# A graph network's lists of runs, built at the end of the messages' program instead of among the region sums

**Profile.** The page is one execution under the profiler, slowest core; times in us unless marked ns, Lnnn a source line. Parts: engine busy times, 40 slices in busy tenths (PEclk is TensorE's granted clock), DMA queues, the critical chain, the costliest instruction groups (busy, mean ns, idle before and its releaser), DMA issues. The chain is left out here.

```text
span 3228.6 us, 56931 instructions
## 1 busy us (share of the span) xinstructions
PE 2052.8 (64%) x18002; PEld 1362.7 (42%) x18002; DVE 2510.7 (78%) x4978; ACT 1001.2 (31%) x2286; POOL 2241.3 (69%) x2187
## 2 busy tenths in 40 slices
PE   4655555555555656666666666764795566658886
PEld 3222222222222223333443444443684555547776
DVE  7877777777777777777887778774878999968887
ACT  3222222222222222222222222221577776631001
POOL 2777777777777777777777777775234666658885
PEclk6878788888888788888888888886755877769999
DMA  8544434333333344444444445443665999989997
GB/s 243 165 126 127 126 126 153 96 97 95 95 93 94 96 122 125 131 139 141 132 144 135 141 149 156 147 130 102 197 199 161 360 395 376 378 325 404 391 401 293
DMA packets 237918, 605.83 MB, mean 188 GB/s; under 512 B 86223, under 2 KB 103503, under 8 KB 225079
## 3 DMA queue, kind: packets, MB, share of 16 engines
q1 hardware_dynamic: 163151, 385.88, 37.2%
q0 software_dynamic: 67488, 210.15, 17.5%
q10 hardware_dynamic: 7088, 7.31, 1.0%
HBM read 403.92 MB, written 199.25 MB: 187 GB/s over the span
## 5 line engine op out<-in xcount | busy, mean ns | idle before, releaser
L1418 POOL DMA_INDIRECT region_rows<-x_space,pos x1664 | 1639.9, 985 | 525.9 <-issue 521.3
L1214 PE MATMUL ps_rc<-ident,work 128*128 128x128 f32 x832 | 171.6, 343 | 752.4 <-DVE work L1314 752.4
L1121 ACT CAST x_space<-ps_rc 128x512 bf16<-128x512 f32 x208 | 121.7, 585 | 1453.9 <-PE ps_rc L1214 1453.9
L1214 PEld LDWEIGHTS ps_rc<-ident,work 128*128 128x128 f32 x832 | 111.9, 171 | 927.1 <-issue 927.1
L1303 DVE TENSOR_REDUCE rank<-work 128x8 f32<-128x784 f32 x208 | 323.4, 1555 | 21.4
L1207 PE MATMUL ps_fx<-work,w_wf 128*128 128x512 f32 x416 | 250.9, 687 | 54.3 <-ACT work L1112 52.2
L1319 DVE TENSOR_TENSOR work<-ps_rc,x_space 128x512 f32<-128x512 f32 x208 | 143.9, 692 | 115.3 <-ACT x_space L1121 115.3
L1200 PE MATMUL ps_fx<-work,x_space 128*64 128x512 bf16 x1248 | 228.2, 483 | 0.0
L1177 PE MATMUL ps_th<-x_space,w_wf 128*128 128x512 f32 x416 | 224.4, 623 | 0.0
L1299 DVE TENSOR_TENSOR work<-onehot,ps_rc 128x784 f32<-128x784 bf16 x208 | 201.9, 971 | 7.1
L1283 DVE COPY x_space<-edges_space 128x16 f32 (+1 forms) x208 | 41.8, 201 | 210.4 <-DMA region_rows<-x_space,pos 206.0
(11 more groups left out here) (326 smaller groups left out, 5280.7 us busy)
## 6 DMA issues: line engine op xcount, KB each, us to landing
tmp_space<-key_rows SPq DMA_DIRECT2D x98, 576.0 KB, 12.6
x_space<-rbf SPq DMA_DIRECT2D x104, 512.0 KB, 3.8
tmp_space<-rel_rows SPq DMA_DIRECT2D x104, 512.0 KB
region_rows<-x_space,pos POOLq DMA_INDIRECT x1664
tmp_space<-region_rows SPq DMA_DIRECT2D x48, 441.0 KB, 4.0
tmp_space<-region_rows SPq DMA_DIRECT2D x25, 588.0 KB, 4.9
region_rows<-x_space SPq DMA_DIRECT2D x12, 1176.0 KB, 6.4
tmp_space<-region_rows SPq DMA_DIRECT2D x25, 539.0 KB, 4.5
```

Of the source, the lines that this page charges most:

```text
L1214: last = e.transpose(ps_cnt[:, t * P:(t + 1) * P], product[:, t * P:(t + 1) * P], ident[:, :])
L1418: e.indirect_dma_start(out=region_rows, out_offset=bass.IndirectOffsetOnAxis(ap=pos[j][:, t:t + 1], axis=0), in_=rows_f[j][:, t, :], in_of ...
```

**Starting point.**

- time, median of 3 runs: 3233.64 us (3231.76 to 3238.77)
- the profiled execution: 3230.44 us
- its span in the profile: 3228.6 us
- VectorE busy: 2510.7 us, 78%
- GpSimd busy: 2241.3 us, 69%
- TensorE busy (matmuls): 2052.8 us, 64%
- ScalarE busy: 1001.2 us, 31%
- scatters (L1418), 1664 of them: 1639.9 us busy, 985 ns each

**Reference program.**

```python
def _L0_gnn_ref(x, i, j, rbf, Wf1, bf1, Wf2, bf2, Wl, bl, gamma, beta):
    Wxh = x @ Wl.T + bl
    h = jax.nn.silu(rbf @ Wf1.T + bf1)
    f_ij = h @ Wf2.T + bf2
    msg = f_ij * Wxh[j]
    agg = jax.ops.segment_sum(msg, i, num_segments=x.shape[0])
    y = x + agg
    mu = jnp.mean(y, axis=-1, keepdims=True)
    var = jnp.var(y, axis=-1, keepdims=True)
    return (y - mu) * jax.lax.rsqrt(var + 1e-05) * gamma + beta

def _L1_gnn_ref(x, edge_index, edge_weight, W1, b1, W2, b2):
    src = edge_index[0]
    dst = edge_index[1]
    msg = x[src] * edge_weight[:, None]
    agg = jax.ops.segment_sum(msg, dst, num_segments=x.shape[0])
    h = agg + x
    h = jax.nn.relu(h @ W1 + b1)
    return h @ W2 + b2

edge_index = jnp.stack([src, dst])
x = _layernorm(x + _L0_gnn_ref(x, src, dst, edge_attr_64, ...))
x = _layernorm(x + _L1_gnn_ref(x, edge_index, edge_weight, ...))
```

**Modification.** The instructions that make the lists up to their entries now follow VectorE's last instruction of `sorted_messages`, with the matmuls that they need on TensorE; the semaphores and tiles that both stages use are set up ahead of both. `within` (the product of the two comparisons) stays in the region sums, now ahead of block 0, and the gathering of the lists, `lists` and `valid_rows` stay at their blocks. The tables `starts`, `pairs` and so on move from `spaces[0]` to `work`, and the comparisons read `ranks` and the ends from PSUM instead of SBUF. The new functions are those of before but for what the diff shows.

```diff
@@ TensorE, end of sorted_messages
                     last.then_inc(rk, 1)
-                    e.matmul(ps_pairs[0:NB, 0:PAIRS], zeros[:, 0:NB], empty, start=False, stop=True).then_inc(s_go, 1)
+                    e.matmul(ps_pairs[0:NB, 0:PAIRS], zeros[:, 0:NB], empty, start=False, stop=True).then_inc(pt, 1)
+                    e.wait_ge(d_, n_pairs)
+                    e.matmul(ps_table[0:NB, 0:NB], by_octet, ident[0:NB, 0:NB], start=True, stop=False)
+                    e.matmul(ps_table[0:NB, 0:NB], late_counts, ident[0:NB, 1:NB + 1], start=False, stop=True).then_inc(pt, 1)
+                    e.wait_ge(d_, n_counts)
+                    e.matmul(ps_rank[0:NB, 0:NB], tri[0:NB, 0:NB], extras_b, start=True, stop=True)
+                    e.matmul(ps_cnt[:, 0:NB], ones[0:NB, :], extras_b, start=True, stop=True).then_inc(pt, 1)
@@ VectorE, end of sorted_messages
+                    def places_of_extras():
+                        e.wait_ge(pt, 3)
+                        step(e.tensor_copy(ranks, ps_rank[0:NB, 0:NB]))
+                        step(e.tensor_reduce(high, ps_cnt[:, 0:NB], AX.X, ALU.max))
+                        step(e.tensor_scalar(near_i[:, :], high, EXTRA + 0.5, None, ALU.is_lt))
+                        step(e.tensor_tensor(ps_ends, ranks, extras, ALU.add))
+                    def from_rank():
+                        step(e.tensor_tensor(chosen, places_, ps_rank[0:NB, 0:NB].unsqueeze(2).broadcast_to([NB, NB, EXTRA]), ALU.is_ge))
+                    def to_end():
+                        step(e.tensor_tensor(not_past, places_, ps_ends.unsqueeze(2).broadcast_to([NB, NB, EXTRA]), ALU.is_lt))
...
+                    step = stepper(e, d_)
+                    pair_counts()
+                    late_pairs()
+                    extra_runs(counts_())
+                    places_of_extras()
+                    from_rank()
+                    to_end()
+                    list_entries()
@@ TensorE, region sums
                     for b in range(NB):
-                        if b == COUNTS - 2:
-                            e.wait_ge(d_, n_pairs)
-                            e.matmul(ps_table[0:NB, 0:NB], by_octet, ident[0:NB, 0:NB], start=True, stop=False)
-                            e.matmul(ps_table[0:NB, 0:NB], late_counts, ident[0:NB, 1:NB + 1], start=False, stop=True).then_inc(pt, 1)
-                        if b == STARTS - 2:
-                            e.wait_ge(d_, n_counts)
-                            e.matmul(ps_rank[0:NB, 0:NB], tri[0:NB, 0:NB], extras_b, start=True, stop=True)
-                            e.matmul(ps_cnt[:, 0:NB], ones[0:NB, :], extras_b, start=True, stop=True).then_inc(tot, 1)
                         if b == LOOKUP:
@@ VectorE, region sums
                     for b in range(NB):
-                        if b == PAIRS_AT:
-                            pair_counts()
-                        if b == LATE_AT:
-                            late_pairs()
-                        if b == COUNTS:
-                            ends = counts()
-                        if b == COUNTS + 2:
-                            extra_runs(ends)
-                        if b == RANKS:
-                            places_of_extras()
-                        if b == RANKS + 4:
-                            from_rank()
-                        if b == RANKS + 10:
-                            to_end()
-                        if b == RANKS + 16:
+                        if b == 0:
                             within()
-                        if b == RANKS + 20:
-                            list_entries()
                         if b == LISTS:
                             lists()
```

More of the change, by code:

```diff
@@ L941, in program @@
         early_ew = tmp_space[:, early_keys_at + EARLY_TILES:early_keys_at + 2 * EARLY_TILES]
+        list_sem = stage_sems(1)
+        LIST_SEMS = 2
+        d_, pt = (list_sem(f"l_{k}") for k in ("d", "pt"))
+        lists_at = S * T * RW // 2
+        mains, others = (spaces[0][0:NB, lists_at + k * 2 * NB:lists_at + (k + 1) * 2 * NB].rearrange("p (c k) -> p c k", k=2)
+                         for k in range(2))
+        chosen, not_past = (a[0:NB, b:b + NB * EXTRA].rearrange("p (c n) -> p c n", n=EXTRA)
+                            for a, b in ((spaces[0], lists_at + 4 * NB), (work, 0)))
+        table = lambda k: work[0:NB, NB * EXTRA + k * NB:NB * EXTRA + (k + 1) * NB]
+        pairs, sum_a, sum_b, starts, extras, ranks, ends_ = (table(k) for k in range(7))
+        extras_b = table(7)[:, 0:NB // 2].bitcast(BF16)
+        by_octet, late_counts = ends_, ranks
+        late = late_space[0:NB, :]
+        late_blocks = chosen.rearrange("p c n -> p (c n)")[:, 0:NB * T].rearrange("p (n t) -> p n t", t=T)
+        ps_table = ps_agg[1]
+        ps_ends = ps_rank[0:NB, NB:2 * NB]
+        n_pairs = 6
+        n_counts = n_pairs + 2 + 2 * (NB - 1).bit_length() + 2 + 1 + LEVELS + 1
+        n_starts = n_counts + 12
+        assert NB * (EXTRA + 8) <= work.shape[1] and lists_at + (4 + EXTRA) * NB <= spaces[0].shape[1]
         def sorted_messages():
@@ L1401, in _, with pair_counts @@
                                                 op0=ALU.is_gt, op1=ALU.mult))
+                    def pair_counts():
+                        e.wait_ge(pt, 1)
+                        step(e.tensor_reduce(by_octet, ps_pairs[0:NB, 0:NB * TQ].rearrange("p (n t) -> p n t", t=TQ), AX.X, ALU.add))
+                        step(e.tensor_scalar(late, ps_pairs[0:NB, NB * TQ:PAIRS], -1.0, None, ALU.add))
+                        step(e.tensor_tensor(late_blocks, block_iota[0:NB, :, :], late[:, None, :].broadcast_to([NB, NB, T]),
+                                             ALU.is_equal))
@@ new lines, in late_pairs, with counts_ @@
+                    def late_pairs():
+                        step(e.tensor_reduce(late_counts, late_blocks, AX.X, ALU.add))
+                        step(e.tensor_tensor(by_octet, by_octet, late_counts, ALU.add))
+                        step(e.tensor_scalar(late_counts, late_counts, -1.0, None, ALU.mult))
+                    def counts_():
+                        e.wait_ge(pt, 2)
+                        step(e.tensor_copy(pairs, ps_table[0:NB, 0:NB]))
+                        step(e.tensor_copy(sum_a, pairs))
+                        a, b, k = sum_a, sum_b, 1
+                        while k < NB:
+                            step(e.tensor_copy(b[:, 0:k], a[:, 0:k]))
+                            step(e.tensor_tensor(b[:, k:NB], a[:, k:NB], a[:, 0:NB - k], ALU.add))
+                            a, b = b, a
+                            k *= 2
+                        return a
@@ new lines, in extra_runs @@
+                    def extra_runs(ends):
+                        step(e.tensor_tensor(starts, ends, pairs, ALU.subtract))
+                        step(e.tensor_scalar(starts, starts, block_row[0:NB, :], None, ALU.add))
+                        step(e.tensor_scalar(extras, pairs, (LEVELS + 1) * RUN + 0.5, 4.0 * EXTRA, ALU.is_gt, ALU.mult))
+                        for k in range(LEVELS):
+                            step(e.scalar_tensor_tensor(out=extras, in0=pairs, scalar=(k + 1) * RUN + 0.5, in1=extras,
+                                                        op0=ALU.is_gt, op1=ALU.add))
+                        step(e.tensor_copy(extras_b, extras))
@@ new lines, in places_of_extras @@
+                    def places_of_extras():
[4 more added lines that the diff above has]
+                        step(e.tensor_tensor(ps_ends, ranks, extras, ALU.add))
+                    places_ = iota[0:NB, None, 0:EXTRA].broadcast_to([NB, NB, EXTRA])
@@ new lines, in from_rank, with list_entries @@
+                    def from_rank():
+                        step(e.tensor_tensor(chosen, places_, ps_rank[0:NB, 0:NB].unsqueeze(2).broadcast_to([NB, NB, EXTRA]), ALU.is_ge))
+                    def to_end():
+                        step(e.tensor_tensor(not_past, places_, ps_ends.unsqueeze(2).broadcast_to([NB, NB, EXTRA]), ALU.is_lt))
+                    def list_entries():
+                        step(e.tensor_copy(mains[:, :, 0], starts))
+                        step(e.tensor_copy(mains[:, :, 1], pairs))
+                        step(e.tensor_scalar(ranks, ranks, -1.0, float(RUN), ALU.add, ALU.mult))
+                        step(e.tensor_tensor(others[:, :, 0], starts, ranks, ALU.subtract))
+                        step(e.tensor_tensor(others[:, :, 1], pairs, ranks, ALU.add))
@@ L1483, in region_sums_and_source_rows @@
         def region_sums_and_source_rows():
-            own = stage_sems(1)
+            own = stage_sems(1, LIST_SEMS)
             R, SUMS = 5, 4
@@ L1495, in region_sums_and_source_rows @@
                 "p (n t) -> p n t", t=later_tiles(b))
[L1496 to L1504, removed]
+            assert 2 * half <= lists_at
             starts_ = list(range(0, NB, 7))
@@ L1514, in region_sums_and_source_rows @@
```

(17 more changed lines are left out.)

**Forecast.** GpSimd's scatters were taken to bound the messages, and TensorE and VectorE alternating the region sums. Gaps of 24.8 us, less 5, gave about 20; less 2 for a later start 18, 17 kept: 3217 us, range 3209 to 3229.

**Outcome.** Run time stayed within half a per cent, down by 0.32%.

The changed kernel takes 3221.39 us (median of 8 runs, 3215.65 to 3226.96) against 3233.32 us of the kernel before (median of 8, 3230.9 to 3238.77): a ratio of 0.9968, 95% interval 0.9955 to 0.9981. On a second chip, where the experiments ran, it was 3235.76 against 3243.75 us, 0.9978 (0.9968 to 0.9988). So the change is worth 8 to 12 us (the two intervals together: 4 to 15 us).

What follows compares the result with a forecast made beforehand.

Steps and rivals of the forecast that it cites:

- the gaps of TensorE: Region sums: with two buffers of places, list instructions pass straight through to TensorE, which waits; gaps summed to 24.8 us.
- the gain in the region sums: Region sums: removing list work closes TensorE's gaps of 24.8 us, of which about 20 us are kept.
- took off 5: Region sums: 5 us deducted, as gaps hold norms' instructions or other waits would meet them, VectorE having little to spare.
- the 20 us: Region sums: about 20 us kept as the gain from moving the list instructions out.
- what does not fit under the scatters: End of messages: 23.5 us of moved work against 23.34 idle, some taken by the passage; region sums begin 2 us later.
- the 23.5 us of the forecast: End of messages: moved groups of 21.9 us plus two trips to TensorE of under 1 us each.
- The product at the head of the region sums: Head of the region sums: costs nothing, as VectorE waited 5.68 us there for the first keys.
- A denser TensorE may be granted less clock: After the 20 - 2 = 18 us gain: 17 us kept, since a denser TensorE may get less clock.
- the range (4 to 24 us less than before): Whole kernel: predicted 3217 us, range 3209 to 3229.

**Why the prediction was right in its direction and in its range, and one term of it was too large.**

The forecast was 3217 us, 16 us less than before; 12 us less came out on one chip and 8 on another.

- **Main cause: VectorE's list instructions no longer delay TensorE in the region sums.** That is worth 20.9 us in the region sums (224.96 to 204.08 us with the gathering of the lists at its old blocks). TensorE's gathering, which the change moved as well, takes 12 of them back. With the two comparisons and their product (3.2 us each on VectorE) put back among the blocks, the gaps of TensorE were back (3.78, 2.96 and 3.33 us), and the region sums took 213.23 us instead of 204.08: 9.2 of 9.6 us are paid. The forecast had said this, by the gaps of TensorE, and it held.
- **The step that failed: the gain in the region sums.** The forecast summed TensorE's gaps to 24.8 us, took off 5, kept 20 and put nothing in their place. The stage gained 8.6 us in the first trace of the changed kernel (224.96 to 216.36 us) and 9.0 in the second. The change moved the gathering too, from blocks 46 to 70 to blocks 2 to 26, and the forecast overlooked that line. The early blocks have eleven tiles, TensorE is the bound there, and the gathering took back what the lists' leaving had given: blocks 0 to 25 took 62.45 us before and 63.35 after. With the gathering alone put back at block 46, they took 52.04 us, the whole stage 204.08, and the kernel 3223.78 us against 3235.76 of the changed and 3243.75 of the kernel before on that chip. The stage then gains 20.9 us. So the 20 us were the right size for the list work; what was missing is a cost of 12 us for the early place. About 9.4 us of it are the gathering (10.9 us in blocks 0 to 25, less 1.5 in blocks 46 to 71), and about 2.5 us `lists` and `valid_rows`, which follow it (4.2 us in blocks 25 to 46, less 1.7 in blocks 71 to 97). The split is an estimate by stretches of blocks, as they were moved together.
- **The end of the messages: what does not fit under the scatters was to cost 2 us.** The passage took 1.0 us longer, 24.54 against 23.51 us from VectorE's last old instruction on, but not for that reason. All of the work fits, with 1 us to spare: with 6.5 us more of it the passage grew by 5.5. GpSimd's program also waits for its scatters to land, and their last packet ends 0.9 us after the last issue. The work was also shorter than the 23.5 us of the forecast, 22.0 us with its two trips to TensorE, since the list entries took 1.3 us instead of 3.0. And the 1.0 us was also there when VectorE ended its lists 6.3 us ahead of GpSimd's last issue. It is GpSimd's last issue that ends 1.0 us later after VectorE's last old instruction (21.9 us instead of 20.9). Of that 0.9 us is there before VectorE's first list instruction: the 17th scatter from the end starts 0.64 us behind the start of the last old instruction, and before the change 0.24 us ahead of it. The 16 steps from there on take 20.34 us instead of 20.19. Why GpSimd stands 0.9 us further back is open.
- **The product at the head of the region sums costs nothing**: so it was, as VectorE still waited 2.81 us for the first keys behind it.
- **A denser TensorE may be granted less clock (1 us).** In blocks 2 to 26 the granted clock was 0.50, against 0.66 to 0.89 before. Density was not the reason: with the gathering elsewhere the engine was just as busy (19.92 of 20 us) and had 0.91. The sums alone hardly feel the clock, 1.93 us a block at 0.50 and 1.91 at 1.00; the gathering does. Where a block with a gather had the full clock in another trace, it took 2.37 us, 0.33 of them for the gather, and otherwise 2.59 us with 0.52. Over 25 blocks that is an estimated 5 us, a part of what the early gathering costs.
- The stages add up: 9.0 us of region sums less 1.0 of passage are the 8.0 us measured on the second chip, and 20.9 less 1.0 are the 20.0 of the kernel with the late gathering. The kernel before was traced on the first chip only, so this agreement has some luck in it. On the first chip 12 us were measured where its traces give 7.6; that lies inside the interval (6 to 15 us), and the runs do not show more.
- There is luck in the total too. The region sums gained less than half of what the sum had for them, and the range (4 to 24 us less than before) was wide enough to take that in.

**What to carry to other kernels.**

Here, work of an engine that ran close to another was paid nearly in full among the blocks (9.2 of 9.6 us), and it was free under a stage that a third engine bounds, up to that engine's end: measure the idle stretch and the work, here 23.3 and 22.0 us. When work is moved, all that depended on it can move too, and each piece wants its own place: the gathering was nearly free where its engine had slack (eight tiles a block) and cost 12 us more, with its followers, when it began where there was none (eleven tiles). Read every constant of a diff before costing it.

**What the runs showed of the hardware that was not expected.**

VectorE and GpSimd hold each other up in some instructions. In the changed kernel the product of two f32 tensors in SBUF (3.16 us) starts when GpSimd copies early keys (all engines, changed kernel; then GpSimd alone in the kernel where the product stands at block 38):

```profile
2232.27 3.91 POOL L1976 COPY edges_space<-tmp_space 128x168 bf16<-128x168 bf16 x2
2232.53 3.16 DVE L1878 TENSOR_TENSOR x_space<-x_space,work 98x2940 f32<-98x2940 f32 x1
```

```profile
2241.92 0.63 POOL L1980 COPY edges_space<-tmp_space 128x168 bf16<-128x168 bf16 x2
```

The same two copies take 3.91 us beside the product and 0.63 us without it; the product itself is not slower (3.21 us among the blocks of the kernel before). The Trainium skill, "GPSIMD Engine Reference", section "Key points", says that GpSimd shares its SBUF interfaces with VectorE and contends with instructions that have two SBUF inputs; the trace agrees. Here it costs nothing, as nobody waits for those keys. The two comparisons that ran beside the scatters read PSUM and SBUF, and each issue still took 0.96 us.

It goes the other way too. In the kernel before, VectorE's places of a block of nine tiles took 0.84 to 0.89 us with GpSimd idle, and up to 1.83 us beside its instructions for the normalizations:

```profile
2332.00 1.39 POOL L1962 TENSOR_TENSOR agg<-agg,x_space 128x448 f32<-128x448 f32 x1
2332.33 1.81 DVE L1907 TENSOR_TENSOR x_space<-edges_space,iota_rep 128x1152 bf16<-128x1152 bf16 x1
...
2335.09 0.88 DVE L1907 TENSOR_TENSOR x_space<-edges_space,iota_rep 128x1152 bf16<-128x1152 bf16 x1
```

The granted clock of TensorE was at its lower level, 1.2 GHz (0.50), nearly throughout where the f32 gathers stood between the sums: in the kernel before (0.51 at 2362 to 2382 us), the changed one and the one with the late gathering (0.50 at 2357 to 2377 us), with the engine busy for 19.8 to 20.0 of 20 us, while the sums alone had 0.91 at 19.92 us. There are exceptions: the first two or three of the late gathers had the higher level (2.4 GHz), in the second trace of the changed kernel the clock was at it for 3.4 us among the gathers, and in the kernel with more work at the end of the messages for 10 us. That kernel shows what the clock is worth there (timeline of TensorE; then two stretches: busy us and instructions of PE, PEld, DVE, ACT and POOL, granted clock, DMA share, GB/s):

```profile
2264.32 0.40 PE L1800 MATMUL ps_ag<-x_space 98*30 98x2 f32 x8
2264.65 2.12 PE L1810 MATMUL ps_fx<-tmp_space,x_space 128*128 128x64 bf16 x33
2266.69 0.40 PE L1800 MATMUL ps_ag<-x_space 98*30 98x2 f32 x8
...
2271.69 0.58 PE L1800 MATMUL ps_ag<-x_space 98*30 98x2 f32 x8
2272.21 2.13 PE L1810 MATMUL ps_fx<-tmp_space,x_space 128*128 128x64 bf16 x33
2274.27 0.58 PE L1800 MATMUL ps_ag<-x_space 98*30 98x2 f32 x8
```

```profile
2262.00:2267.00 5.00, 5.00 (x91) 4.89 (x90) 2.48 (x6) 1.03 (x6) 0.00 (x0) 1.00 0.86 282
2270.00:2275.00 5.00, 5.00 (x83) 4.85 (x82) 2.13 (x5) 0.68 (x4) 0.31 (x1) 0.50 0.72 216
```

From start to start a gather takes 0.33 us at the higher level and 0.52 at the lower; the sums of a block behind it take 2.04 and 2.06 us. The Trainium skill, "TensorE: Matmul & The Clock Gate", section "What's actually happening", describes a gate with two levels, released by activity; what of the activity differs here, no run shows.
